# Attention with value matmuls grouped by two steps, maxima 20 steps ahead, and twelve expert weight buffers

**Trace summary.** One profiled execution on the slowest core, in us unless ns is written; L12 is line 12 of the kernel. 1 busy time (PEld: TensorE's weight loads), 2 busy tenths in 40 slices (PEclk: granted clock), 3 DMA queues, 4 the chain that ended last, 5 costly groups with the idle time before them and its releaser, 6 DMA issues.

```text
span 1703.1 us, 36927 instructions
## 1 busy us (share of the span) xinstructions
PE 1431.1 (84%) x12032; PEld 672.1 (39%) x12032; DVE 1096.2 (64%) x3118; ACT 742.0 (44%) x1186; POOL 241.1 (14%) x381
## 2 busy tenths in 40 slices
PE   6888999999999899999899999897900099998980
PEld 4451133333333233333333333223700098888870
DVE  5559978778788688778678778201789822222226
ACT  2440045555556455555456556574400044444430
POOL 3332000000000000000000000001300134444440
PEclk9995589999999999999999999998955599999995
DMA  6999500311312212303203200002630069899966
GB/s 211 338 350 280 190 6 5 117 54 46 91 43 73 66 39 74 95 9 91 78 9 91 80 5 5 8 8 72 216 111 0 7 197 255 253 260 255 258 162 203
DMA packets 199015, 200.55 MB, mean 118 GB/s; under 512 B 30320, under 2 KB 188016, under 8 KB 197776
## 3 DMA queue, kind: packets, MB, share of 16 engines
q1 hardware_dynamic: 189648, 186.01, 35.5%
q0 software_dynamic: 9216, 12.59, 4.0%
HBM read 145.56 MB, written 57.14 MB: 119 GB/s over the span
## 4 chain that ended last, share of the span: by engine, by line
PE 52%; DMA 14%; DVE 14%; issue 10%; ACT 6%; POOL 2%; POOLq 0%; SPq 0%; DVEq 0%; ACTq 0%
PE banks L1188 14%; PE banks L1227 14%; PE banks L1238 13%; DMA summed<-y_sb,idx_s 13%; ACT probs L690 5%; PE banks L1202 5%; DVE dump L860 4%; DVE top_i L985 2%; DVE top_v L982 2%; DVE logits L989 2%; POOL parts L569 2%; PE banks L1322 2%; PE banks L1388 2%; DVE mpart L864 1%; PE banks L1250 1%
## 5 line engine op out<-in xcount | busy, mean ns | idle before, releaser
L690 ACT ACTIVATE probs<-banks 128x1024 f32<-128x1024 f32 (+3 forms) x640 | 538.6, 893 | 501.9 <-PE banks L1202 408.7
L860 DVE CUSTOM_DVE_ANT_0 dump<-banks,bq_sb 128x512 f32<-128x512 f32 (+3 forms) x896 | 519.5, 630 | 114.7 <-PE banks L1227 113.4
L1227 PE MATMUL banks<-K,Q 96*128 96x512 bf16 (+3 forms) x1280 | 473.1, 378 | 16.5 <-issue 9.8
L1188 PE MATMUL banks<-Q,K 99*128 99x512 bf16 (+3 forms) x1280 | 402.9, 352 | 19.4 <-ACT probs L690 15.3
L1238 PE MATMUL banks<-probs,Vs 128*32 128x512 f32 (+3 forms) x2560 | 300.3, 541 | 0.2 <-ACT probs L690 0.2
L1227 PEld LDWEIGHTS banks<-K,Q 96*128 96x128 bf16 x1280 | 125.0, 98 | 361.0 <-DVE mpart L860 199.9
L864 DVE TENSOR_REDUCE mpart<-banks 128x1 f32<-128x512 f32 (+3 forms) x384 | 190.1, 551 | 68.0 <-PE banks L1227 67.0
L1388 PE MATMUL banks<-xgT,w_sb 128*128 128x128 f32 x1536 | 198.1, 289 | 1.2 <-DVE xgT L1041 1.2
L1388 PEld LDWEIGHTS banks<-xgT,w_sb 128*128 128x128 f32 x1536 | 189.0, 200 | 10.3 <-issue 10.3
L1188 PEld LDWEIGHTS banks<-Q,K 99*128 99x128 bf16 x1280 | 119.5, 98 | 183.4 <-ACT probs L690 122.5
L749 ACT ACTIVATE hid<-banks,b_c 128x128 f32<-128x128 f32 x384 | 108.4, 372 | 129.6 <-PE banks L1388 129.4
(11 more groups left out here) (131 smaller groups left out, 1043.4 us busy)
## 6 DMA issues: line engine op xcount, KB each, us to landing
w_sb<-L_ffn_W SPq DMA_DIRECT2D x240, 256.0 KB
bq_sb<-bias_wide SPq DMA_DIRECT2D x8, 2048.0 KB, 8.8
Q<-q_split SPq DMA_DIRECT2D x32, 384.0 KB, 3.7
K<-k_split SPq DMA_DIRECT2D x32, 384.0 KB, 4.6
v_groups<-v_st SPq DMA_DIRECT2D x8, 1024.0 KB, 5.9
Vs<-v_groups SPq DMA_DIRECT2D x8, 1024.0 KB, 5.3
q_split<-parts SPq DMA_DIRECT2D x16, 384.0 KB, 4.3
k_split<-parts SPq DMA_DIRECT2D x16, 384.0 KB, 3.5
```

Source lines behind the costliest of these rows:

```text
L690: nc.scalar.activation(probs[:, kt % 2, half, :, q0:QB], ps[:, 2 * half:2 * half + 2, q0:QB], ACT.Exp).then_inc(s["exp_done"], 1)
L860: V.tensor_tensor_reduce(out=dump[:, place, 0:width], in0=bank[:, 0:width], in1=bq_sb[:, p, h, col:col + width][:, ::-1], scale=1.0, scala ...
L1188: last = mm(ps[:, h, q0:QB], lhsT=Ks[p][0:ROWS + MROWS, h, kt * P:(kt + 1) * P], rhs=Qs[p][0:ROWS + MROWS, h, qb * QB + q0:(qb + 1) * QB], ...
L1227: mm(ring_bank(g - 1, (qb, kt, h))[:, 0:(hi - lo) * P], lhsT=Qs[p][0:ROWS, h, i * P:(i + 1) * P], rhs=Ks[p][0:ROWS, h, lo * P:hi * P], sta ...
```

**Old kernel.**

| what | value |
|---|---|
| time, median of 3 runs | 1703.65 us (1697.96 to 1705.16) |
| the profiled execution's own time | 1704.93 us |
| its span in the profile | 1703.1 us |
| mean granted TensorE clock | 0.908 of full |
| busy TensorE, VectorE, ScalarE, GpSimd | 1431.1, 1096.2, 742.0, 241.1 us |
| TensorE in 300 to 600 us | busy 288.38 us, granted clock 0.99 |
| TensorE in 1340 to 1600 us | busy 221.75 us, granted clock 0.93, DMA engines 0.80 busy |
| 2 MB bias load, issue to landing | 8.8 us |
| TensorE's idle time before the expert's token transposes, over a gather | 27.6 us |

**Task.**

```python
# x: (2, 2048, 256), 16 heads of 16; E = 48 experts, S = 4 slices, D = M = 256, cap = 128 tokens an expert
scores = einsum('bhqd,bhkd->bhqk', q, k) / sqrt(16) + rel_bias      # causal
attn   = softmax(where(causal, scores, -inf))
x      = layernorm(x + (attn @ v) @ WO.T + bO)
vals, idx = top_k((x @ Wr.T).T, 128); w = softmax(vals)              # per expert
h   = gelu(einsum('ecd,esdm->ecsm', x[idx], W1) + b1)
y   = (einsum('ecsm,esmk->ecsk', h, W2) + b2).reshape(E, cap, D) * w
out = layernorm(x + zeros.at[idx].add(y))
```

**Modification.** Value matmuls are issued every second step, for two key tiles at once, and the probabilities get four buffers in place of two. The maxima are computed 20 steps ahead of their scores in place of 40, with fixed steps for turning and storing their rows and for turning the outputs; the body before the first group has 20 steps. The experts get twelve weight buffers: two are filled during attention, ten after the normed tokens are stored, the rest as experts end. An expert's weights come in two transfers in place of five, each partition's part of a slice of W1 being one run of two rows, and the token transposes take every second column to match. Gathers run six experts ahead, with indices copied by VectorE. Some buffers (bk, probs, w1, w2) are allocated in other places.

```diff
@@ -50,7 +50,11 @@
 WLEN = 1152
 HALF = NT // 2
 NBUF = 4
-WLOADS = S + 1
+WBUF, LOW = 12, 2
+LATER = 8
+GAHEAD = 6
+NIDX = 8
+WLOADS = 2
 PAIR = 2 * P
 PAIRS = T // PAIR
 FBUF, FT = 4, 4
@@ -58,6 +62,10 @@
 QFREE, VFREE, RFREE = 4, 4, 2
 SCORE_STEPS = [0, 4, 12, 24]
 GROUP_STEPS = 40
+NPROB = 4
+AHEAD = 20
+ROWS_AT = {5: (0, 2), 21: (0, 3), 25: (1, 0), 33: (1, 1)}
+OUT_AT = {1: (-1, 3), 5: (0, 0), 13: (0, 1), 25: (0, 2)}
 
 
 def wait(eng, sem, count):
...
+def max_step(t):
+    return ((t + AHEAD) // GROUP_STEPS,) + unit_of_step((t + AHEAD) % GROUP_STEPS)
+def has_max(g, t):
+    return not isinstance(g, int) or 0 <= g + max_step(t)[0] < GROUPS
+def has_rows(g, t):
+    return t in ROWS_AT and (not isinstance(g, int) or 0 <= g + ROWS_AT[t][0] < GROUPS)
+def has_out(g, t):
+    return t in OUT_AT and (not isinstance(g, int) or g + OUT_AT[t][0] >= 0)
+def body_steps(g):
+    return range(GROUP_STEPS - AHEAD if isinstance(g, int) and g < 0 else 0, GROUP_STEPS)
...
@@ -282,6 +315,10 @@
         yT = sc("yT", [P, 2, 2, P], F32)
         gate_c = sc("gate_c", [P, NBUF, 1], F32)
         y_sb = sc("y_sb", [P, 2, D], F32)
+        with ExitStack() as hs:
+            sh = sb_in(hs)
+            w1_of += [sh(f"w1_{w}", [P, S, DT, M], F32) for w in range(LOW, WBUF)]
+            w2_of += [sh(f"w2_{w}", [P, S, 2 * KO], F32) for w in range(LOW, WBUF)]
...
 
-            for sl in range(S):
-                sp.dma_start(w1_sb[:, n, sl, :, :],
-                             W1[bass.ds(e, 1), sl].rearrange("e (t p) m -> p (e t) m", p=P)).then_inc(w_loaded[n], 16)
-            sp.dma_start(w2_sb[:, n, :, :],
-                         W2[bass.ds(e, 1)].rearrange("e s (p j) k -> p (e s) (j k)", p=P)).then_inc(w_loaded[n], 16)
+            sp.dma_start(w1_of[n][:, :, :, :], W1[e:e + 1].rearrange("e s (p t) m -> p (e s) t m", p=P)
+                         ).then_inc(w_loaded[n], 16)
+            sp.dma_start(w2_of[n][:, :, :], W2[e:e + 1].rearrange("e s (p j) k -> p (e s) (j k)", p=P)
+                         ).then_inc(w_loaded[n], 16)
...
                 next_hg = hg + p
-                for qb in range(NQB):
-                    if qb == 0:
-                        max_rows(g, p, NQB - 1)
-                        if has_before:
-                            store_att(g - 1, hg - 1 + p, 1 - p, NQB - 1)
-                            if has_next:
-                                sp.wait_ge(s["pv_done"], GROUP_STEPS * g)
-                                load_bias_k(next_hg, 1 - p)
-                                load_values(next_hg, 1 - p)
-                    else:
-                        if has_next:
-                            max_rows(g + 1, 1 - p, qb - 1)
-                        store_att(g, hg, p, qb - 1)
+                if has_before:
+                    store_att(g - 1, hg - 1 + p, 1 - p, NQB - 1)
+                    if has_next:
+                        sp.wait_ge(s["pv_done"], GROUP_STEPS * g)
+                        load_bias_k(next_hg, 1 - p)
+                        load_values(next_hg, 1 - p)
+                max_rows(g, p, 2)
+                store_att(g, hg, p, 0)
+                store_att(g, hg, p, 1)
                 if has_two_on:
 
                     sp.wait_ge(s["negmax_done"], NQB * g + NQB)
                     load_bias_q(hg + 1, p)
-                    for c in range(4):
+                max_rows(g, p, 3)
+                if has_next:
+                    max_rows(g + 1, 1 - p, 0)
+                store_att(g, hg, p, 2)
+                for c in range(4):
+                    if c == 2 and has_next:
+                        max_rows(g + 1, 1 - p, 1)
+                    if has_two_on:
 
                         sp.wait_ge(s["s_ready"], 2 * (GROUP_STEPS * g + SCORE_STEPS[3] + 4 * c + 4))
...
-            for n in range(NBUF // 2):
-                expert_load(sp, n, n)
-            max_rows(0, 0, 2)
-            for n in range(NBUF // 2, NBUF):
+            for n in range(LOW):
                 expert_load(sp, n, n)
             phase(0, 0, 0)
...
                 sp.wait_ge(x1_stored[u], 16 * PAIRS)
             sp.dma_start(acc_dram[:, :], x1_dram[:, :]).then_inc(s["acc_copied"], 16)
+            for e in range(LOW, WBUF):
+                expert_load(sp, e, e)
 
...
-                for n in range(NBUF):
-                    sp.wait_ge(s["yT_ready"], NBUF * i + n + 1)
-                    expert_load(sp, NBUF * i + NBUF + n, n)
+            for k in range(E - WBUF):
+                sp.wait_ge(s["yT_ready"], k + 1 + LATER * k // (E - WBUF - 1))
+                expert_load(sp, WBUF + k, k % WBUF)
 
 
...
 
 
-            def gather(e, n):
-                nc.gpsimd.tensor_copy(idx_c[:, n, :], idx[:, bass.ds(e, 1)]).then_inc(s["idx_copied"], 1)
+            def gather(e, j):
                 hold(pool, s["idx_copied"], e + 1, s["pool_passed"])
                 nc.gpsimd.indirect_dma_start(
-                    out=xg[:, n], out_offset=None, in_=x1_dram,
-                    in_offset=bass.IndirectOffsetOnAxis(ap=idx_c[:, n, :], axis=0)).then_inc(gathered[n], 16)
-            def scatter(e, n, more):
-                nc.gpsimd.tensor_copy(idx_s[:, n, :], idx[:, bass.ds(e, 1)]).then_inc(s["idx_kept"], 1)
+                    out=xg[:, j % NBUF], out_offset=None, in_=x1_dram,
+                    in_offset=bass.IndirectOffsetOnAxis(ap=idx_c[:, j % NIDX, :], axis=0)
+                    ).then_inc(gathered[j % NBUF], 16)
+            def scatter(e, w, more):
                 if more:
-                    hold(pool, s["xg_turned"], e + 1, s["pool_passed"])
-                    gather(e + NBUF, n)
-                hold(pool, s["idx_kept"], e + 1, s["pool_passed"])
+                    hold(pool, s["xg_turned"], e + GAHEAD - NBUF + 1, s["pool_passed"])
+                    gather(e + GAHEAD, w + GAHEAD)
                 hold(pool, s["y2_scaled"], e + 1, s["pool_passed"])
                 hold(pool, s["scattered"], 16 * e, s["pool_passed"])
                 nc.gpsimd.indirect_dma_start(
-                    out=acc_dram, out_offset=bass.IndirectOffsetOnAxis(ap=idx_s[:, n, :], axis=0),
-                    in_=y_sb[:, n % 2], in_offset=None, compute_op=ALU.add).then_inc(s["scattered"], 16)
-            pool.wait_ge(s["top_sel"], 4)
+                    out=acc_dram, out_offset=bass.IndirectOffsetOnAxis(ap=idx_s[:, w % NBUF, :], axis=0),
+                    in_=y_sb[:, w % 2], in_offset=None, compute_op=ALU.add).then_inc(s["scattered"], 16)
             for u in range(2):
                 pool.wait_ge(x1_stored[u], 16 * PAIRS)
             gather(0, 0)
 
             pool.wait_ge(s["wexp"], 2)
             nc.gpsimd.partition_all_reduce(allred[:, 1], pexp[:, :], P, bass.bass_isa.ReduceOp.add).then_inc(s["allmax"], 1)
-            for n in range(1, NBUF):
-                gather(n, n)
+            for j in range(1, GAHEAD):
+                wait(pool, s["xg_turned"], j - NBUF + 1)
+                gather(j, j)
             pool.wait_ge(s["acc_copied"], 16)
-            for n in range(NBUF):
-                scatter(n, n, True)
-            with pool.Fori(1, E // NBUF - 1) as i:
-                for n in range(NBUF):
-                    scatter(NBUF * i + n, n, True)
-            for n in range(NBUF):
-                scatter(E - NBUF + n, n, False)
+            SB = 8
+            for w in range(SB):
+                scatter(w, w, True)
+            with pool.Fori(1, E // SB - 1) as i:
+                for w in range(SB):
+                    scatter(SB * i + w, w, True)
+            for w in range(SB):
...
-                            wait(act, s["pv_done"], step - 1)
-                        nc.scalar.activation(probs[:, kt % 2, half, :, q0:QB],
+                            wait(act, s["pv_done"], step - NPROB + 1)
+                        nc.scalar.activation(probs[:, kt % NPROB, half, :, q0:QB],
                                              ps[:, 2 * half:2 * half + 2, q0:QB], ACT.Exp).then_inc(s["exp_done"], 1)
...
-            schedule(du, (0, 0))
+            def group_dve(g, p):
+                for t in body_steps(g):
+                    dg, qb, kt = max_step(t)
+                    pm = p if dg == 0 else 1 - p
+                    if has_max(g, t):
+                        if qb == 0 and kt == 0:
+                            dve.wait_ge(biasq_loaded[pm], 8 * (g + dg - pm) + 16)
+                        maxima(g, pm, t)
+                    if t in SCORE_STEPS and has_out(g, t + 1):
+                        dq, q = OUT_AT[t + 1]
+                        take_output(g + dq, q)
+                    if has_rows(g, t):
+                        dq, q = ROWS_AT[t]
+                        finish_rows(g + dq, q, ring_bank(g, ("rows", t)))
+                    if has_out(g, t):
+                        dq, q = OUT_AT[t]
+                        normalise(g + dq, q, ring_bank(g, ("out", t)))
+                    if has_max(g, t) and kt == 4 * qb + 3:
+                        negate_max(g + dg, qb)
```

(144 more changed lines are left out.)

90 lines of the change are left out of this document (28 added, 62 removed).

**Effect.** Run time went up by 1.6%.

The kernel after takes 1729.37 us, median of 4 runs (1728.85 to 1732.68); the kernel before took 1702.22 us beside it. The ratio is 1.0161, 95% interval 1.0136 to 1.0187: slower by 1.6%.

The account below looks back on a forecast made before the run. The prediction took TensorE to be busy through both attention and experts. Gains of 30 (lead), 15 (pairing) and 32 us (experts), less costs of 10 and 20 us, made 47 us less: 1657 us, between 1625 and 1690.

Parts of the forecast that it names:

- the gain of the pairing: Attention: grouping value matmuls saves their fixed part, about 0.2 us a pair, up to 30 us over 160 pairs; 15 us taken.
- the bound of the experts: Expert stage: 6.13 us an expert falls to 5.45, near the last two's 5.43 us spacing; 32 us less.
- The lead of 20 steps in place of 40: Attention: 20 steps of maxima alone and 20 of scores alone become 20 joint steps; 30 us less.
- wide reductions beside narrow scores: Attention: wide maxima fall beside narrow scores, where VectorE is slower; about 1.5 us a group, 10 us more in all.
- The rows' round trip behind the bias load: Last query block's maxima rows, reloaded behind the 2 MB bias load: about 3 us stall in each of seven groups, 20 us.

**Why the prediction was wrong.**

The forecast was 47 us less, 1657 us. The kernel took 1729 us, 27 us more than before. Two steps failed, the gain of the pairing and the bound of the experts; the new issue order of the maxima had no term; and one cost that I feared did not come. The pairing alone turned 15 us of gain into some 60 us of loss, as much as the whole miss of 72 us.

**Main cause: the values of two steps in one run.** The prediction took TensorE's busy time as what binds in attention, counted 0.2 us of fixed part saved a pair, halved the sum because VectorE binds some steps, and booked 15 us of gain; that a longer run of value matmuls could starve the other engines had no term. The fixed part was sized rightly: the value matmuls of two key tiles together took 1.92 us, those of two tiles apart 2 x 1.06. But with nothing else changed than the pairing (and four probability buffers), the kernel before went from 1705.15 to 1764.23 us, 3.5% slower (3.2 to 3.8%), 59 us in place of minus 15. The buffers are not the cause: with them kept and the values put back in every step the kernel after fell from 1729.37 to 1695.93 us.

In attention TensorE serves two engines in a fixed order, and both have little in store: the scores have one set of banks, so ScalarE owns work for two exponentials (1.94 us), and the maxima have three banks, three wide reductions of VectorE at 0.61 us each, 1.8 us. A value run of 1.07 us a step hides behind that. A run of 1.92 us every second step does not, as the scores that ScalarE needs next come only behind it: in the stretch of scores alone ScalarE idled 1.26 us where it had idled 0.27 us, and a pair went from 4.17 to 5.03 us, in pairs of two full-width steps without bias. When the run began ScalarE had 1.24 us of exponentials left there, and in a joint pair of the kernel after VectorE had 0.98 us of reductions. Over all 20 pairs of the last group the pairing cost 6.8 us, 0.34 us each. In the next step TensorE has no value matmuls to fill its waits for ScalarE and VectorE, so the time is not won back. That ScalarE's wait is enough for a loss is shown: the last group, with no maxima in it, grew from 95.0 to 101.8 us by pairing alone. The seven groups with maxima grew by 7.9 us each, 1.1 us more. In the joint steps both engines idle in the same pairs (VectorE 1.46 us, ScalarE 1.75 us in one pair of the kernel after); how the loss there divides between them no run tells.

The Trainium skill's page "Perfetto Trace Analysis" (section Identifying Performance Opportunities) says that the same gap, repeating on the engine that should be saturated, can mean that SBUF or PSUM is short for the next tile. The trace has such gaps, 1.26 us of ScalarE in three pairs in a row, with one set of banks for the scores; no run gave the scores a second set.

**The issue order of the maxima** (three in a row ahead of the scores, then the fourth) had no term in the forecast. In groups 1 to 6 it costs 3.1 us in each group of 40 steps when the values are single (127.2 against 124.1 us) and nothing when they are paired (131.0 against 131.7 us; the kernel before has 122.4 us). So undoing the pairing alone gave 1695.93 us, and undoing both 1676.67 us.

**The lead of 20 steps in place of 40** came out near the forecast, as far as single runs tell. The prediction gave 30 us for 20 steps fewer of each lone kind, less 10 us for wide reductions beside narrow scores: 20 us net. With the value matmuls and the order put back, attention began 43.9 us earlier, its seven joint groups took 13.6 us more (866.5 against 852.9 us) and the last one 11.0 us more: 19.3 us less.

**The rows' round trip behind the bias load** (maxima that are stored and reloaded three steps before they are needed), 20 us in the forecast, cost nothing that shows. I took the 2 MB load to be queued right before the rows. The timeline of the kernel after shows SyncE's issues and ScalarE:

```profile
762.83 0.39 SPq L388 DMA_DIRECT2D bq_sb<-bias_wide  x1
770.65 0.36 SPq L446 DMA_DIRECT2D row_max<-m_rows  x1
772.67 0.79 SPq L449 DMA_DIRECT2D Q<-row_max  x1
```

```profile
775.52 0.66 ACT L725 ACTIVATE probs<-banks 128x256 f32<-128x256 f32 x2 [1.89 <-PE banks L1234]
776.73 2.00 ACT L725 ACTIVATE probs<-banks 128x1024 f32<-128x1024 f32 x2 [0.55 <-PE banks L1220]
```

The bias load was issued at 762.83 and landed 9.7 us later; the rows' store was issued 7.8 us after it, their reload at 772.67, and the exponentials of the step that needs them began at 776.73, 1.2 us after those of the step before. ScalarE's idle time before that step was 0.55 us in each of the seven joint groups, where the kernel before had 0.91. So the load had a long start on the rows, and their store still made its way in at most 2.0 us.

**The experts** were to fall from 6.13 to 5.45 us each, 32 us. The gathers did stop delaying TensorE (27.6 us of waits before, 6.1 us after), but it waited 16.9 us for the experts' outputs in VectorE's hands where it had waited 1.6 us. An expert came to 5.80 us, and the stage from the first hidden matmul to the last scatter-add's end fell only from 306.3 to 297.1 us. The step that failed was the bound: I read the last two experts' spacing as what fewer weight loads and gathers would give, while each scatter-add waits for the one before. A scatter-add took 3.6 to 7.8 us, with about 0.8 us to the next, and the 48 of them took 280.0 us from the first's start to the last's end, 5.83 us each: they set the pace. In the kernel before they took 288.3 us, 6.01 us each, and held 69.2% of the chain that ended last over 1400 to 1700 us, so its 6.13 us an expert were already theirs. With half of the scatter-adds left out the stage of weight loads took 260.3 us in place of 276.2, 5.46 us an expert, TensorE's 16.9 us of waits fell to 1.6 us, and TensorE was busy all of 1500 to 1600 us. So the 5.45 us of the forecast are about TensorE's own pace, which the chain did not let it reach.

The Trainium skill's page "DMA: Bandwidth & Descriptors" (section Rules for kernel authors) says to wait for an earlier accumulating DMA's semaphore before another one touches the same bytes; the kernel does so for all experts, and in the kernel after's trace these transfers are the longest part of the chain that ended last, 72.6% of 1400 to 1700 us.

How much the new expert code gave stays open. Pairing alone, with the old expert code, had the weight loads over 281.0 us against 291.6 us in the kernel before, so of the 15.4 us between 291.6 and 276.2 perhaps a third to all is the new code; and all that follows attention took 521.1 us there, 532.3 us in the kernel before and 524.1 us in the kernel after.

Together, in profiled spans of one execution each: +65 us for the pairing (lead, order and experts held the same, 1739.4 against 1674.7 us), -9 for the new order while paired (1730.9 against 1739.4), -19 for the lead and -9 for the experts make +28; the spans of the kernel after and before differ by 27.8 us. The parts are differences of single profiles. The 9 us of the order lie in the seven joint groups (911.6 against 920.4 us), which took 910.9 us in another run with the kernel after's attention, the one without half of the scatter-adds. The 9 us of the experts are no more than what two profiles of the old expert code differ by.

**What to carry to other kernels.**

Where one engine feeds others in a fixed order, batching a piece of its work gains the fixed part saved only if the others hold more work in store when it starts than it lasts (here 1.24 and 0.98 us against 1.92 us); compare the batch's length with what their buffers still hold then, not with the feeder's busy share. A feeder that is busy 96% of the time, as TensorE was in the kernel before from 600 to 900 us, can still be paced by them. And when transfers form a chain in which each waits for the last, count its links times their length before counting what overlaps it.

**What the runs showed of the hardware.**

- An accumulating scatter of 128 rows of 1 KB took 3.64 to 4.13 us in the kernel after for the last six, which began when all weights had landed, and up to 7.76 us (at 1416.41 us) earlier in the stage, beside weight loads and gathers.
- The same expert code took 291.6 us in one profiled execution and 281.0 us in another (the kernel before and the one with pairing alone), so single profiles of this stage can differ by over 10 us.
- TensorE's granted clock had fallen to 0.50, 1.2 GHz, while maxima ran alone (in the kernel after from 140 to 180 us, in the kernel before from 140 to 220 us). In the 20 us in which the scores joined them its mean was 0.90 in the kernel after (180 to 200 us) and 0.92 in the kernel before (220 to 240 us).
